# A two-layer recurrent block: the output stage moved into the last feed-forward layer, per block of 512 tokens

## The edit

The stage of its own is gone. In the last layer the feed-forward stage does its work, block by block, while the layer still runs:

- AO is loaded per block into a part of w1's staging tile, transposed in the middle of the up-projection of the block two later, and split into a high part (ScalarE) and a low part (VectorE). W_o is loaded over the front of w2's staging tile and split once.
- TensorE multiplies tile n of block s-1's AO with W_o right after it has multiplied tile n of block s down. The result goes to the second half of the same accumulator bank of pO.
- The Silu is taken from x2 in SBUF, on ScalarE, after the Gelus of a step; x2 of the last layer is no longer stored. The product is made by VectorE per tile, and the sum by GpSimd per block. The last block has other buffers, its products and sums are made per tile on VectorE, and it is stored tile by tile.
- The device loops over the layers and over the blocks of the feed-forward stage are written out in both layers, so `layer` and `s` are constants and the tensors of the second layer have names of their own (`wb_`, `fb_`).

The diff, without the declarations of semaphores and the removed body of `phase_output`:

```diff
-def phase_feed(nc, K, W, F, layer, X, ln_g, ln_b, b1, w2, b2):
+def phase_feed(nc, K, W, F, layer, X, ln_g, ln_b, b1, w2, b2, AO, x, woc, out):
 
     NS = SUPERS
     N = SUP * P
@@ -1230,20 +1230,31 @@
     w1_st, w1_hi, w1_lo = W.weights
     S = F.sems
     g0 = layer * NS
+    closing = layer == LAYERS - 1
+
+    O = F.closing
+    L = NS - 1
+    a = [w1_st[:, j, 0:SUP * D].rearrange("p (n d) -> p n d", n=SUP) for j in range(2)]
+    by_tile = lambda t, n: t[:, n // 2, n % 2 * D:(n % 2 + 1) * D]
+    gate = [w1_st[:, :, SUP * D:SUP * D + N], gl]
+    spare = K.base[:, :, :, :].rearrange("p t f d -> p (t f d)").rearrange("p (z n d) -> p z n d", z=2, n=SUP)
+    xi = [spare[:, 0], hh[:, 1]]
+    prod = [spare[:, 1], af]
+    wo_st = w2_st[:, 0:KD]
+    res = [w2_st[:, KD:KD + SUP], xr[:, 0]]
+    last = lambda s: int(s == L)
+    a_hi = lambda s: [thi[:, 0, k] if s == L else alo[:, k, HC - 1] for k in range(KD)]
+    a_lo = lambda s: [tlo[:, 0, k] if s == L else O.lo[:, k] for k in range(KD)]
+    tiles = lambda d: d.rearrange("(s n p) d -> s p n d", n=SUP, p=P)
 
     def steps(e, step):
 
-        with e.Fori(0, NS // 2 - 2) as it:
-            step(it * 2 + 1, 1, it)
-            step(it * 2 + 2, 0, it + 1)
-        step(NS - 3, 1, NS // 2 - 2)
-        step(NS - 2, 0, NS // 2 - 1)
-        step(NS - 1, 1, NS // 2 - 1)
-        step(NS, 0, NS // 2)
+        for s in range(1, NS + 1):
+            step(s, s % 2, s // 2)
...
+            def load_a(s):
+                sp.dma_start(a[s % 2], tiles(AO)[s]).then_inc(O.a_loaded[s % 2], 16)
+
+            def load_xi(s):
+                sp.dma_start(xi[last(s)], tiles(x)[s]).then_inc((O.xi_loaded, O.xi_last)[last(s)], 16)
+
+            def finished(s):
+                sp.wait_ge(O.res_ready, ONE + s + 1)
+                sp.dma_start(tiles(out)[s], res[0]).then_inc(O.stored, 16)
+                if s + 1 < L:
+                    load_xi(s + 1)
+
+            def closing_step(s, j, it):
+                if within(s, 2) is not None:
+                    sp.wait_ge(S["hn_ready"], ONE + g0 + s + 1)
+                    load_h(sp, F, layer, X, s + 2, j)
+                if within(s, 1) is not None:
+                    sp.wait_ge(S["xb_ready"], ONE + g0 + s)
+                    load_x(s + 1, 1 - j)
+                if s >= 3:
+                    finished(s - 3)
+                if s >= 2 and s < NS:
+                    sp.wait_ge(O.turned, ONE + s - 2 + 1)
+                    load_a(s)
+
+            if closing:
+                sp.wait_ge(S["w_split"], ONE + 4 * layer + 4)
+                sp.dma_start(wo_st, woc.rearrange("(k p) n -> p k n", p=P)).then_inc(O.wo_loaded, 16)
+                load_a(0)
+                load_a(1)
+                load_xi(0)
+                steps(sp, closing_step)
+                sp.wait_ge(S["hn_ready"], ONE + g0 + NS)
+                load_xi(L)
+                finished(L - 1)
+                for n in range(SUP):
+                    sp.wait_ge(O.res_ready, ONE + L + n + 1)
+                    sp.dma_start(tiles(out)[L][:, n], res[1][:, n]).then_inc(O.stored, 16)
+                sp.wait_ge(O.stored, ONE + (L + SUP) * 16)
+                return
...
+            def gated_sum(s):
+                pool.wait_ge(O.xi_loaded, ONE + (s + 1) * 16)
+                pool.wait_ge(O.prod_ready, ONE + (s + 1) * SUP)
+                pool.wait_ge(O.stored, ONE + s * 16)
+                pool.tensor_tensor(res[0], prod[0], xi[0], ALU.add).then_inc(O.res_ready, 1)
+
             def whole(s, j, it):
 
                 add_b2(s - 1, 1 - j, it - 1 + j)
+                if closing and s >= 3:
+                    gated_sum(s - 3)
                 step(s, j, it)
 
             steps(pool, whole)
+            if closing:
+                gated_sum(L - 1)
...
+                    if closing and ch == HC // 2 and s >= 2:
+                        attended(s - 2)
+
+            def attended(s):
+                act.wait_ge(O.turned, ONE + s + 1)
+                for k in range(KD):
+                    ins = act.activation(a_hi(s)[k], pT[:, k], ACT.Copy)
+                ins.then_inc(O.hi, 1)
+
+            def silus(s):
+                act.wait_ge(S["x2_ready"], ONE + 2 + SUP * (g0 + s + 1))
+                act.wait_ge(O.prod_ready, ONE + s * SUP)
+                act.activation(gate[0], x2[:, s % 2].rearrange("p (k n) d -> p k (n d)", k=KD), ACT.Silu)\
+                   .then_inc(O.gate_ready, 1)
...
+                if closing and s == 1:
+                    act.wait_ge(O.wo_loaded, ONE + 16)
+                    act.activation(O.wo_hi[:, :, :], wo_st, ACT.Copy).then_inc(O.wo_split, 1)
+                if closing and s == NS:
+                    attended(s - 2)
+                    attended(L)
+                if closing and s >= 2:
+                    silus(s - 2)
 
             steps(act, step)
+            if closing:
+                for n in range(SUP):
+                    act.wait_ge(S["x2_ready"], ONE + 2 + SUP * (g0 + L) + n + 1)
+                    act.activation(by_tile(gate[1], n), x2[:, L % 2, n], ACT.Silu).then_inc(O.gate_ready, 1)
...
+            def attended_lo(s):
+                dve.wait_ge(O.hi, ONE + s + 1)
+                for k in range(KD):
+                    ins = dve.tensor_tensor(a_lo(s)[k], pT[:, k], a_hi(s)[k].bitcast(F32), ALU.subtract)
+                ins.then_inc(O.lo_ready, 1)
+
+            def gated_output(s, n):
+                if n == 0:
+                    dve.wait_ge(O.gate_ready, ONE + s + 1)
+                    dve.wait_ge(O.res_ready, ONE + s)
+                dve.wait_ge(O.ao_ready, ONE + s * SUP + n + 1)
+                dve.tensor_tensor(prod[0][:, n], pO[:, n % 2, D:2 * D], by_tile(gate[0], n), ALU.mult)\
+                   .then_inc(O.prod_ready, 1)
+
+            def closing_tile(n):
+                dve.wait_ge(O.gate_ready, ONE + L + n + 1)
+                dve.wait_ge(O.ao_ready, ONE + L * SUP + n + 1)
+                dve.tensor_tensor(by_tile(prod[1], n), pH[:, n // 2, n % 2, 0:D], by_tile(gate[1], n), ALU.mult)\
+                   .then_inc(O.prod_ready, 1)
+                dve.wait_ge(O.prod_ready, ONE + L * SUP + n + 1)
+                if n == 0:
+                    dve.wait_ge(O.xi_last, ONE + 16)
+                    dve.wait_ge(O.res_ready, ONE + L)
+                dve.tensor_tensor(res[1][:, n], by_tile(prod[1], n), xi[1][:, n], ALU.add).then_inc(O.res_ready, 1)
+
             def residual(s, j, it):
                 dve.wait_ge(S["xb_ready"], ONE + g0 + s + 1)
-                dve.wait_ge(S["x2_stored"][j], ONE + (layer * (NS // 2) + it) * 16)
+                if closing:
+                    dve.wait_ge(O.gate_ready, ONE + max(s - 1, 0))
+                else:
+                    dve.wait_ge(S["x2_stored"][j], ONE + (layer * (NS // 2) + it) * 16)
                 for n in range(SUP):
                     if n == SUP - 1 and within(s, 1) is not None:
                         tail_low(s + 1, 1 - j)
+                    if closing and s == L and n == SUP - 1:
+                        gated_output(s - 1, n)
+                        closing_tile(0)
+                        closing_tile(1)
                     dve.wait_ge(S["o_ready"], ONE + (g0 + s) * SUP + n + 1)
+                    if closing and s >= 1 and (s < L or n < SUP - 1):
+                        dve.wait_ge(O.ao_ready, ONE + (s - 1) * SUP + n + 1)
                     dve.tensor_tensor(x2[:, j, n], pO[:, n % 2, 0:D], xb[:, j, n], ALU.add).then_inc(S["x2_ready"], 1)
+                    if closing and s >= 1 and (s < L or n < SUP - 1):
+                        gated_output(s - 1, n)
+                if closing and s == L:
+                    closing_tile(2)
+                    closing_tile(3)
...
+                    if closing and ch == WHOLE - 1 and s >= 2:
+                        attended_lo(s - 2)
...
+                if closing and s >= 4:
+                    pe.wait_ge(O.lo_ready, ONE + s - 3)
...
+            def turn_a(s):
+                pe.wait_ge(O.a_loaded[s % 2], ONE + (s // 2 + 1) * 16)
+                pe.wait_ge(S["hf_ready"], ONE + KD * (g0 + min(s + 4, NS)))
+                pe.wait_ge(O.lo_ready, ONE + s)
+                for k in range(KD):
+                    for n in range(SUP):
+                        ins = pe.transpose(pT[:, k, n * P:(n + 1) * P], a[s % 2][:, n, k * P:(k + 1) * P], K.ident[:, :])
+                ins.then_inc(O.turned, 1)
+
+            def attend(s, n):
+                pe.wait_ge(O.lo_ready, ONE + s + 1)
+                if s == L:
+                    pe.wait_ge(S["act_ready"], ONE + 2 + (g0 + NS) * HC)
+                    bank = pH[:, n // 2, n % 2, 0:D]
+                else:
+                    pe.wait_ge(O.prod_ready, ONE + max(s * SUP + n - 1, 0))
+                    bank = pO[:, n % 2, D:2 * D]
+                ts = slice(n * P, (n + 1) * P)
+                hi, lo = a_hi(s), a_lo(s)
```

(114 more changed lines are left out.)

## The computation

```python
x  = L0_attn_x                                  # 4 x 1024 x 256, float32
xn = layernorm(x)
s  = causal_attention(xn, W_q, W_k, W_v) @ W_o.T          # 16 heads of 16
y  = xn
for l in range(2):                              # DEPTH
    h = shift_token(y); q, k, v = split(h @ wqkv[l])      # 8 heads of 64
    y = y + local_attention(rotary(l2norm(q), l2norm(k)), v) @ wo[l]
    h = layernorm(shift_token(y)) * ln_g[l] + ln_b[l]
    a, g = split(h @ w1[l] + b1[l])             # 682 each
    y = y + (a * gelu(g)) @ w2[l] + b2[l]
out = x + s * silu(y)
```

## Baseline

| | before |
|---|---|
| median of 3 runs | 2072.05 us (2068.73 to 2073.27) |
| profiled execution, its own time | 2068.08 us |
| its span | 2066.3 us |
| TensorE busy | 1863.8 us (90%) |
| VectorE busy | 1521.2 us (74%) |
| ScalarE busy | 1206.2 us (58%) |
| GpSimd busy | 955.0 us (46%) |
| mean granted TensorE clock | 0.95 |

### Its profile

How to read it: one execution, slowest core, us unless ns; L and a number is a source line. 1 busy time by engine, 2 the same in 40 slices (tenths; PEclk the granted TensorE clock), 3 DMA queues, 4 the chain that set the end, 5 groups by cost and what they waited for, 6 DMA issues and landing times. The chain is left out here.

```text
span 2066.3 us, 41715 instructions
## 1 busy us (share of the span) xinstructions
PE 1863.8 (90%) x12960; PEld 1337.3 (65%) x12960; DVE 1521.2 (74%) x4128; ACT 1206.2 (58%) x2501; POOL 955.0 (46%) x797
## 2 busy tenths in 40 slices
PE   5879999999996999999986999689999999699975
PEld 4733333333332788888875888578888887588875
DVE  5667888888872899999985554289999998555424
ACT  3414666666665677777774343267777777443323
POOL 3442122222222777777752333267777776233310
PEclk9868999999998999999998999899999999899988
DMA  5792456446512000000022221200000002211237
GB/s 199 240 185 39 63 75 81 63 65 83 70 21 67 14 26 26 27 27 26 26 66 61 57 58 49 80 14 26 26 26 26 26 26 66 64 34 58 62 119 242
DMA packets 150662, 134.67 MB, mean 65 GB/s; under 512 B 31298, under 2 KB 133118, under 8 KB 150398
## 3 DMA queue, kind: packets, MB, share of 16 engines
q1 hardware_dynamic: 149182, 131.75, 27.4%
q10 hardware_dynamic: 1344, 1.31, 0.2%
HBM read 86.60 MB, written 46.16 MB: 64 GB/s over the span
## 5 line engine op out<-in xcount | busy, mean ns | idle before, releaser
L636 ACT ACTIVATE ca_pr<-ca_pS 128x1024 f32<-128x1024 f32 (+3 forms) x384 | 296.5, 811 | 209.7 <-PE ca_pS L550 169.2
L895 ACT ACTIVATE w_pe<-w_sm,w_nmax 128x256 f32<-128x256 f32 x512 | 253.4, 497 | 140.7 <-DVE w_nmax L1007 140.7
L826 POOL TENSOR_TENSOR w_tsn<-w_qk,w_tab 128x512 f32<-128x512 f32 x124 | 251.0, 2045 | 163.0 <-DVE w_pn L1016 163.0
L470 POOL TENSOR_SCALAR_AFFINE_SELECT ca_pr<-ca_pr 128x256 f32<-128x256 f32 x256 | 103.8, 409 | 386.7 <-ACT ca_pr L636 382.2
L662 DVE CUSTOM_DVE_ANT_0 ca_masked<-ca_pR,ca_later 128x256 f32<-128x256 f32 (+3 forms) x512 | 235.6, 485 | 41.1 <-PE ca_pR L526 38.0
L526 PE MATMUL ca_pR<-ca_ks,ca_qs 96*128 96x512 bf16 (+3 forms) x768 | 220.3, 345 | 16.6 <-DVEq L719 13.2
L1007 DVE CUSTOM_DVE_ANT_0 w_sm<-w_pS,masks 128x256 f32<-128x256 f32 x512 | 185.7, 420 | 21.2 <-PE w_pS L1191 21.1
L666 DVE TENSOR_REDUCE ca_mx<-ca_pR 128x1 f32<-128x512 f32 x256 | 175.6, 686 | 29.0 <-PE ca_pR L526 27.2
L550 PE MATMUL ca_pS<-ca_qs,ca_ks 98*128 98x512 bf16 (+3 forms) x768 | 183.7, 330 | 8.7 <-issue 3.5
L834 POOL TENSOR_TENSOR w_rs<-w_ssc,mhalf 128x16 f32<-128x16 f32 x64 | 187.9, 2935 | 5.3
L1016 DVE TENSOR_SCALAR w_pn<-w_pe,w_rsum 128x256 f32<-128x256 f32 x512 | 186.9, 427 | 4.5
(11 more groups left out here) (166 smaller groups left out, 4423.0 us busy)
## 6 DMA issues: line engine op xcount, KB each, us to landing
QKP<-p_parts SPq DMA_DIRECT2D x32, 384.0 KB, 2.9
ca_qs<-QKP SPq DMA_DIRECT2D x96, 128.0 KB, 6.8
ca_ks<-QKP SPq DMA_DIRECT2D x96, 128.0 KB, 7.2
w_xt<-X SPq DMA_DIRECT2D x64, 128.0 KB, 2.0
X<-w_x SPq DMA_DIRECT2D x64, 128.0 KB, 1.7
f_hh<-X SPq DMA_DIRECT2D x32, 256.0 KB, 4.9
f_xr<-X SPq DMA_DIRECT2D x16, 512.0 KB, 4.9
X<-f_x SPq DMA_DIRECT2D x16, 512.0 KB, 3.3
```

The lines of the kernel that those rows point to most:

```text
L636: act.activation(pr[:, k % 2, pair, :, 0:w], pS[:, pair, :, 0:w], ACT.Exp, scale=CS).then_inc(p_ready, 1)
L826: pool.tensor_tensor(*sines(w, j, z), ALU.mult).then_inc(S["ts_ready"], 1)
L895: ins = act.activation(pe_[:, h], sm[:, n], ACT.Exp, bias=nmax[:, n:n + 1], scale=-1.0, accum_out=sums[:, h:h + 1])
```

## Expected

TensorE was taken to bound the kernel until the last x2, then a 74.7 us output stage of mutual waits and AO loads. 2072.05 - 74.7 + 31 + 5 + 8 - 2 = 2039 us, range 2028 to 2054.

## On the chip

New time over old: 0.9838, so faster.

| | after |
|---|---|
| median of 4 runs | 2037.28 us (2034.93 to 2041.56) |
| before, median of 4 runs | 2071.68 us (2068.73 to 2073.27) |
| ratio | 0.9838, 95% interval 0.9817 to 0.9859 |
| profiled execution, its own time | 2041.56 us |
| its span | 2039.8 us |

The kernel became faster by 34.4 us; 2039 us had been forecast. In a second measurement the changed kernel took 2036.07 us, a ratio of 0.9821 (0.9805 to 0.9838). Terms that are read from these two traces are to be held against 26.5 us, not against 34.4 us.

A forecast was written before the change was run, and what follows sets the result against it.

The forecast's parts named there:

- The stage's 74.7 us go: Output stage after the last x2: its whole 74.7 us vanish, with first loads, x2's store and reload, and barrier.
- TensorE takes back 3.9 us a block, 31 us: Last feed-forward layer: 8 transposes (1.03 us) and 24 matmuls (2.9 us) per block, eight blocks, nearly all added.
- A new end of 5 us: After the last down-projection: residual, Silu, product and sum on one tile, 2 us, then the last store, 3.4 us.
- New waits of about 1 us a block, 8 us: Last layer: Silu behind last Gelu and table load, product freeing the third tile's accumulator; 8 us with last block's stalls.
- the sum had 44: What returns to the layer and its end: 31 us of TensorE work, 5 of new end, 8 of waits.
- Written-out loops bring 2 us: Loops written out: saved back edges estimated at 2 us, which code loading may take.
- the sum of 33 us: Whole kernel's forecast gain: 74.7 us gone, 31, 5 and 8 back, 2 saved by the loops.
- the fold: Output stage moved into the last layer: 74.7 us gone against 31, 5 and 8 us coming back.
- The rival: Last layer: ScalarE's extra 4.6 us and GpSimd's 2.4 us sum delay TensorE every block, 56 us, about 2087 us; slower 0.04.

The follow-up runs named there:

- the early store: Changed kernel with x2 of the last layer stored to X again for seven of eight blocks, ahead of a step's loads on SyncE: 2049.33 us, ratio 0.9880.
- the later store: Changed kernel with the same seven blocks of x2 stored to X, each one step later, after its step's loads: 2038.55 us, ratio 0.9844.

## Afterwards

### Why the total was met although two of its terms were not

The main cause of the 34.4 us is that the output stage stopped being a stage of its own. Behind the last x2 the kernel before ran 74.7 us (1991.64 to 2066.3 us) in which TensorE had 30 us of work at full clock; the rest was waiting for AO's loads (19.5 us, 8.1 of them for the first), for products and casts (8.9 us), work made longer by a lowered clock (0.79 granted on average), and a last store. Folding it into the layer brought 23 to 27 us: with the loops written out alone the kernel took 0.9949 of the time before, with the whole change 0.9838 (0.9821 in a second measurement), and the difference is uncertain by 5 to 6 us. The second cause is the written-out loops themselves, about 10 us (7 to 14).

- The stage's 74.7 us go. That held: the span ends 4.2 us behind the last matmul of the layer (2035.61 to 2039.8 us).
- TensorE takes back 3.9 us a block, 31 us. Measured 0.87 + 4 x 0.71 = 3.7 us a block, 29.7 us; TensorE's busy time in a step grew by 4.3 us. The estimate was sound for the work. That all of it lies on the path was too simple: with Gelu in the place of Silu, so that ScalarE changes no table, taking 15 us of the attention product's matmuls out brought only 5.5 us, since TensorE's wait for the gated product came back with 6.8 us.
- A new end of 5 us. Measured 4.2 us; the last block is stored tile by tile, so what stands behind the last sum is one tile's store, 2.1 us (2037.66 to 2039.8), in place of 3.4.
- New waits of about 1 us a block, 8 us, at the third tile of the down-projection, whose accumulator comes free only behind the late Silu and its table load. The size was about right and the place was not. TensorE's waits from 1785 us to the layer's end are 20.9 us now, 9.9 us before, so 11 us. The third tile waits for the product with 9.3 us in all, and with Gelu in Silu's place this fell to 0.4 us and the kernel took 9 to 12 us less, so the late gate is a real cost. But the same tile had waited 7.6 us before, for x2; with the 3.2 us that are left of that wait it grew by only 4.9 us, 1.7 of them because VectorE splits W_o first. The wait in the up-projection, which the prediction did not have, grew by 4.6 us (0.4 to 5.0): 0.7 us in each of the four steps in which VectorE's low split takes 3.01 us beside GpSimd's sum, in place of 1.23, and 2.0 us once, a wait that the kernel before with its loops written out has too. In some runs a halved granted clock behind the 3.2 us wait costs another 2.5 us. With 29.7 of work, 11 of waits, 2.5 of clock and 4.2 at the end, 47 us come back in the profiled execution where the sum had 44.
- Written-out loops bring 2 us. This is the step that failed. The kernel before with both loops written out took 10.4 us less, with the layer loop alone 6.9 us less. About 3 us are seen at the boundary between the layers. The 2 us had been put without a row behind them. What the rest of the 10 us is, no run shows.
- So the sum of 33 us met the measured 34.4 us because the fold was put 4 to 8 us too high and the loops 8 us too low. The range held and the decomposition did not, and that the two errors cancelled is luck. Both are as uncertain as the ratios, 3 to 6 us.
- The rival, that ScalarE's added work and the sum on GpSimd would all stand in TensorE's way (56 us in place of 8), did not come true: a step grew by 1.0 us of idle time and not by 7, and taking the table loads away brought 9 to 12 us. The Trainium skill, page "ScalarE: Activation LUTs", section "What ACT_TABLE_LOAD costs", states 1283 ns for the load and another 1380 ns of drain at each switch. The trace agrees with the first number (1.28 us) and shows no second one: the load starts 0.02 us behind the cast before it, the Silu 0.01 us behind the load.
- Was it the HBM traffic? The stage had its DMA engines busy for 0.73 of its time, so it was a fair rival. With the store of x2 put back where it holds no load up, the kernel took 2.5 us more, within the measurement's uncertainty. With the same store ahead of the loads it took 9 to 12 us more. AO of the last block was then asked for 27 us later and TensorE waited 4.7 us for it, at the end, where nothing hides it; and x came late for GpSimd's sum, which waited 6 us for it and made two steps in the middle 2 us longer each. That x2 is no longer loaded again either, another 4.2 MB, was not tested by itself.

On the loops, the Trainium skill, page "Runtime: NRT & Kernel Launch", section "Instruction fetch mechanics", says that a taken branch out of the fetched window stalls the engine. The first layer's feed-forward stage, whose block loop of two turns is written out as well, took 209.7 us from its first variance to its last bias either way, so no such stall is seen at the block loop; that the layer loop's 6.9 us are of that kind is not shown.

What stays open: where the rest of the loops' 10 us lies, beyond the 3 us at the boundary, what the sum on GpSimd costs, and what makes up the 11 us between the fastest and slowest run of the changed kernel, of which one place explains 2.5 us.

### What to carry to other kernels

A short stage that is bound by waits is best priced as its whole length less its TensorE work at full clock; then look in the receiving stage for the hand-over (here a gate behind a table load) that releases a two-deep buffer, and for the wait that stands there already: only what is longer than that is new. When a change also touches a loop, price the loop by itself: a total that comes out right may be two errors. And put a store that waits for late data behind every load that does not, on the queue that issues both.

### What was not expected of the hardware

An elementwise operation of VectorE over 128x1024 elements took 1.23 us by itself and 3.01 us when it began while GpSimd made its own sum of that size, in each of four steps of the changed kernel.

The same idle gap of 3.2 us of TensorE, in the step in which W_o is split, was followed by about 7 us at a halved clock (a granted clock of 0.71 and 0.61 in two stretches of 5 us) in three profiled executions (twice the changed kernel, once the early store) and by a full clock in three others (the later store, and the two with Gelu in Silu's place). The gap of 1.5 us that the kernel before has there was followed by a full clock. The changed kernel, which has this gap, spreads over 11 us from run to run (2030.76 to 2041.73 us), the kernel before over 4 us (2068.97 to 2073.10 us on the same chip).
